# Attention with a quantised gate on one chip: six x buffers, V by pairs of heads, fillers placed by ScalarE's time, transposes by DMA, and the Wk cast on VectorE and POOL

## What was changed

- x has six load buffers in the first part instead of four (the two `x2` buffers are shared). Weights Wv and Wq are loaded in two pieces each (columns 0 to 127, then the rest), w8 by itself and last.
- V is computed by pair of heads for a whole chunk (32 matmuls of 128 columns in `pm`), not by tile for all heads (8 of 512 columns). In the first part three V groups and one q group are made, instead of eight V tiles and one q group.
- The pairs of chunks 7, 1 and 0 are mixed at the end. `on` has four buffers.
- Fillers are placed by a model of the times of TensorE and ScalarE inside `Plan`, not by a credit for each iteration.
- x quantised is transposed by a DMA on SyncE's queue, not by TensorE into `pm` and a copy by VectorE; the two quantising operations (`pq`) move from VectorE to POOL, and VectorE's small operations on `amx` become two.
- The cast of Wk goes from ScalarE and POOL to VectorE and POOL, after the first two tiles are normalised; the first `kk` waits for each quarter by itself. ScalarE runs one dummy exponential ahead of its work.
- The swapped copies of q for chunks 4 to 7, 1 and 0 go into dead parts of `xnT` instead of the three `qS` buffers.

```diff
-NON = 3
+NON = 4
 NQS = 3
+NX = 6
-QAHEAD = 4
-NV1 = 8
-ORDER = (2, 3, 4, 5, 6, 7, 1, 0)
+PAIRS = [(c, P) for c in (2, 3, 4, 5, 6) for P in range(4)] + [
+    (7, 0), (1, 0), (1, 1), (0, 0), (7, 1), (1, 2), (0, 1), (7, 2), (1, 3), (0, 2), (0, 3), (7, 3)]
+EARLY = {16: ("v", 0, 0), 20: ("v", 1, 0), 24: ("q", 2, 0), 28: ("v", 2, 0)}
...
 # first_part
-        for e in (("load", 0), ("load", 1), ("wk",), ("load", 2), ("load", 3), ("stats", 0),
-                  ("stats", 1), ("cast",), ("norm", 0), ("norm", 1), ("stats", 2), ("tr", 0)):
+        for e in (("load", 0), ("load", 1), ("wk",), ("load", 2), ("load", 3), ("load", 4), ("load", 5),
+                  ("stats", 0), ("norm", 0), ("stats", 1), ("norm", 1), ("cast", 0), ("tr", 0),
+                  ("cast", 1), ("stats", 2), ("tr", 1), ("stats", 3)):
...
-            if i == 5:
-                add(("wv",))
-            if i == 12:
-                add(("wq",))
+            for at, w in ((6, ("wv", 0)), (12, ("wq", 0)), (23, ("wv", 1)), (26, ("wq", 1)), (29, ("w8",)),
+                          (10, ("cst",))):
+                if i == at:
+                    add(w)
...
-            if i + 4 < NT:
-                add(("load", i + 4))
-            if i + 3 < NT:
-                add(("stats", i + 3))
+            if i + NX < NT:
+                add(("load", i + NX))
+            if i + 4 < NT:
+                add(("stats", i + 4))
...
 # second_part: a model of the times decides where a filler goes
+            for unit in (0, 1):
+                u = 2 * n + unit
+                st["pe"] = max(st["pe"], A.get(u - 3, 0.0) + 0.15) + (0.12 if diag and unit else 0.225)
+                st["act"] = max(st["act"], st["pe"] + 0.27) + ((0.81, 0.38)[unit] if diag else 0.915)
+                A[u] = st["act"]
...
+            credit = min(credit + pace(n), 9.0)
+            while todo or st["open"]:
+                start = max(st["pe"], st["bank"]) if st["open"] is None else st["pe"]
+                if start + 0.2165 > A[2 * n] + FILL:
+                    if credit < 1.0 or start > st["pe"] + 0.4:
+                        break
+                    credit -= 1.0
+                if not advance():
                     break
...
 # sync_program
+            elif e[0] == "xt":
+                n = plan.at(*e)
+                s.wait_ge(s_pq, n + 1)
+                if n >= 2:
+                    s.wait_ge(s_bank, plan.bank("f", prepared[n - 2]) + 1)
+                s.dma_start_transpose(out=xqT[n % 2][:], in_=xqb[:]).then_inc(s_xq[n % 2], 16)
...
 # pool_program
+            elif e[0] == "pq":
+                i, n = e[1], plan.at(*e)
+                g.wait_ge(s_pmx, 3 * n + 3)
+                g.tensor_scalar(x2[n % 2][:], x2[n % 2][:], qinv[:, i:i + 1], MAGIC,
+                                ALU.mult, ALU.add).then_inc(s_pq1, 1)
+                g.wait_ge(s_pq1, n + 1)
+                if n >= 1:
+                    g.wait_ge(s_xq[(n - 1) % 2], 16 * ((n - 1) // 2 + 1))
+                g.tensor_scalar_sub(xqb[:], x2[n % 2][:], MAGIC).then_inc(s_pq, 1)
...
 # vector_program
+            if e[0] == "cast":
+                j = 2 * e[1]
+                v.wait_ge(s_wk[j], 16)
+                v.tensor_copy(Wk[:, 2 * j:2 * j + 2, :], staged(j)).then_inc(s_wkc[0], 1)
...
-            elif e[0] == "xt":
-                i, n, b = e[1], plan.at(*e), plan.bank(*e)
-                v.wait_ge(s_bank, b + 1)
-                v.tensor_copy(xqT[n % 2][:], pm[:].bitcast(BF16).rearrange(
-                    "p (k f) -> p k f", k=8)).then_inc(s_free, 1)
...
 # tensor_program
+        def value(bank, c, P, j, k):
+            return t.matmul(bank[:, 128 * j:128 * j + 128], xnT[:, c, k, 128 * j:128 * j + 128],
+                            Wv[:, k, 128 * P:128 * P + 128], start=(k == 0), stop=(k == 7))
...
-            elif e[0] == "xt":
-                n, b = plan.at(*e), plan.bank(*e)
-                pv = pm[:].bitcast(BF16)
-                bank_free(b)
-                t.wait_ge(s_pq, n + 1)
-                for k in range(8):
-                    ins = t.transpose(pv[:, 128 * k:128 * k + 128],
-                                      xqb[:, 128 * k:128 * k + 128], idb[:])
-                ins.then_inc(s_bank, 1)
```

More of the change, by code:

```diff
@@ L87, in first_part @@
                 add(("norm", i + 2))
[L88 to L91, removed]
+            if last:
+                add(("ev",) + last)
+                if last[0] == "q":
+                    add(("swap",) + last[1:])
+            last = EARLY.get(i)
+            if last:
+                add(("ea",) + last)
+            if i + NX < NT:
+                add(("load", i + NX))
             if i + 4 < NT:
-                add(("load", i + 4))
@@ L94, in first_part, with groups @@
-            if i + 3 < NT:
-                add(("stats", i + 3))
+                add(("stats", i + 4))
+        if last:
+            add(("ev",) + last)
         add(("scat", NT - 1))
[L97 to L102, removed]
+    def groups(self):
+        index, early = self.index, set(EARLY.values())
         groups = []
[L104 to L110, removed]
-            for j in range(4):
[L112 to L128, removed]
@@ new lines, in groups @@
+        first = {}
+        for c, P in PAIRS:
+            first.setdefault(c, index[c, 2 * P, 0])
+        chunks = list(first)
+        for c, P in PAIRS:
+            at = index[c, 2 * P, 0]
+            gate = self.gate_due(c) - 20
+            groups.append((min(at - 4, gate), 1, ("q", c, P)))
+            for b in range(c + 1) if c == FIRST else (c,) if c > FIRST else ():
+                groups.append((min(at + b, gate) if b == c else at + b, 0, ("v", b, P)))
+        for c in chunks:
+            for j in range(4):
+                groups.append((self.gate_due(c) - 19 + 4 * j, 2, ("f", 4 * c + j)))
@@ L130, in second_part, with gate_due @@
+        groups = [g for g in groups if g[2] not in early]
+        return sorted(groups)
+    def gate_due(self, c):
+        m = self.pair[c, 0]
+        if m + NON < len(PAIRS):
+            c1, P1 = PAIRS[m + NON]
+            return self.index[c1, 2 * P1, c1]
+        return len(self.its) - 10
     def second_part(self):
@@ L132, in second_part @@
         N = len(its)
[L133 to L145, removed]
-                seq.append(item[1])
[L147 to L184, removed]
@@ L186, in ready @@
-        def ready(m):
-            c = order[m][0]
-            return all(4 * c + j in gated for j in range(4))
-        def leave(m):
[L191 to L195, removed]
+        groups = self.groups()
+        todo = [g[2] for g in groups]
+        due = {g[2]: g[0] for g in groups}
+        tiles = [g[1] for g in todo if g[0] == "f"]
+        done = set(EARLY.values())
+        out_at, sc_of = set(), {c: 0 for c in range(8)}
@@ new lines, in second_part, with emit @@
+        waiting, pend, later, timed = [], [], [], []
+        st = {"pe": 0.0, "bank": 0.0, "open": None, "k": 0, "n": 0, "act": 0.0, "prep": 0, "fdone": 0}
+        A = {}
+        ready = {}
+        gated = set()
+        stage = {}
+        def emit(upto):
+            while True:
+                items = [x for x in timed if x[0] <= upto]
+                if not items:
+                    return
+                item = min(items, key=lambda x: x[0])
+                timed.remove(item)
+                when, e = item
+                if (e[0] == "xt" and tiles.index(e[1]) >= st["fdone"] + 2
+                        or e[0] == "pq" and tiles.index(e[1]) > stage.get("xts", 0)):
+                    timed.append((upto + 0.5, e))
+                    continue
+                seq.append(e)
+                when = max(when, upto - 1.0)
+                if e[0] == "pl":
+                    timed.append((when + 7.0, ("pn", e[1])))
+                elif e[0] == "pn":
+                    timed.append((when + 3.5, ("pm", e[1])))
+                elif e[0] == "pm":
+                    timed.append((max(when + 2.5, stage.get("xt", 0.0) + 4.0), ("pq", e[1])))
+                elif e[0] == "pq":
+                    stage["pq"] = when
+                    stage["n"] = stage.get("n", 0) + 1
+                    timed.append((when + 3.5, ("xt", e[1])))
+                    prepare(when + 3.5)
+                elif e[0] == "xt":
+                    stage["xt"] = when
+                    stage["xts"] = stage.get("xts", 0) + 1
+                    ready[e[1]] = when + 4.2
+                elif e[0] == "st" and e[1] + 2 < len(PAIRS):
+                    seq.append(("res", e[1] + 2))
@@ new lines, in prepare, with free @@
+        def prepare(when):
+            n = st["prep"]
+            if n < len(tiles) and stage.get("n", 0) >= n - 1 and st["fdone"] >= n - 3:
+                timed.append((when, ("pl", tiles[n])))
+                st["prep"] += 1
+        def free(g):
+            kind = g[0]
+            if kind == "f":
+                c = g[1] // 4
```

(210 more changed lines are left out.)

245 lines of the change are left out of this document (120 added, 125 removed).

## The computation

```python
xn  = _layernorm(x, axis=-1)                        # x: (4, 4096, 1024) f32
qkv = einsum('bsd,de->bse', xn, qkv_weights)        # 16 heads of 64
a   = softmax(causal(q @ k.T / sqrt(64)))
s   = heads(a @ v)
# gate: one int8 scale for each row
x_scale = maximum(amax(abs(xn)), 1e-6) / 127
x_q     = clip(round(xn / x_scale), -128, 127)
y       = (x_q @ weight_q.T) * x_scale * weight_scale + bias
out     = x + s * silu(y)
```

## Baseline

| what | before |
|---|---|
| median of 3 runs | 716.48 us (715.28 to 727.94) |
| the profiled execution, time of the slowest core | 716.71 us |
| its span on core 3, the slowest | 715.2 us (cores 705.5 to 715.2) |
| PE (TensorE) busy | 610.0 us (85%) |
| ACT (ScalarE) busy | 576.2 us (81%) |
| DVE (VectorE) busy | 379.1 us (53%) |
| POOL busy | 161.9 us (23%) |
| exponentials, 576 on ScalarE | 500.6 us, 1,014 ns each |

### One profiled run, no edit

The page is one execution under the profiler, slowest core; times in us unless marked ns, Lnnn a source line. Parts: engine busy times, 40 slices in busy tenths (PEclk is TensorE's granted clock), DMA queues, the critical chain, the costliest instruction groups (busy, mean ns, idle before and its releaser), DMA issues.

```text
span 715.2 us, 20389 instructions; the slowest of 8 cores (705.5 to 715.2 us)
## 1 busy us (share of the span) xinstructions
PE 610.0 (85%) x7680; PEld 331.0 (46%) x7680; DVE 379.1 (53%) x793; ACT 576.2 (81%) x683; POOL 161.9 (23%) x204
## 2 busy tenths in 40 slices
PE   0877799887787989999999999889988999898893
PEld 0766677433333444444444444444434444344342
DVE  1656565157536753664267433564256578842465
ACT  3454466366677989999999999999979999899783
POOL 2233232012211231122112211122113222420122
PEclk9999999999999999999999999999989999999996
DMA  8579941211033023402321023110322222210234
GB/s 236 178 155 207 280 153 67 74 60 46 11 116 118 25 57 90 123 2 62 81 83 46 2 82 95 48 46 2 87 71 81 69 86 88 76 31 17 69 103 126
DMA packets 52863, 61.64 MB, mean 86 GB/s; under 512 B 3360, under 2 KB 43296, under 8 KB 52768
## 3 DMA queue, kind: packets, MB, share of 16 engines
q1 hardware_dynamic: 49216, 56.64, 26.3%
q0 software_dynamic: 3120, 3.15, 3.1%
q10 hardware_dynamic: 432, 0.56, 0.4%
HBM read 49.32 MB, written 8.39 MB: 81 GB/s over the span
## 4 chain that ended last, share of the span: by engine, by line
PE 53%; ACT 13%; DVE 12%; issue 11%; DMA 6%; POOL 3%; SPq 1%; DVEq 1%; POOLq 0%; ACTq 0%
PE sT L720 14%; PE O L745 13%; ACT eT L602 11%; PE pm L662 5%; PE pm L694 5%; PE sT L638 5%; DMA xst<-x 5%; PE pm L682 5%; PE pm L672 2%; PE sT L651 2%; DMA x<-x 2%; DVE amx L488 2%; DVE on L552 1%; DVE bnst L473 1%; ACT th L594 1%
## 5 line engine op out<-in xcount | busy, mean ns | idle before, releaser
L602 ACT ACTIVATE eT<-sT 128x1024 bf16<-128x1024 f32 (+1 forms) x576 | 500.6, 1014 | 59.5 <-PE sT L720 58.4
L745 PEld LDWEIGHTS O<-v_aug,eT 128*128 128x128 bf16 x4224 | 147.3, 99 | 108.5 <-issue 106.3
L745 PE MATMUL O<-v_aug,eT 128*128 128x65 bf16 x4224 | 181.7, 196 | 15.9 <-DVE on L552 8.8
L720 PE MATMUL sT<-qS,kT 64*128 64x512 bf16 (+1 forms) x576 | 181.1, 370 | 6.8 <-ACT eT L602 5.9
L720 PE MATMUL sT<-xnT,kT 64*128 64x512 bf16 (+3 forms) x528 | 167.5, 370 | 11.8 <-ACT eT L602 10.0
L458 POOL TENSOR_TENSOR z<-z,biaB 128x512 f32<-128x512 f32 x32 | 41.0, 1281 | 172.0 <-DVE z L526 172.0
L682 PE MATMUL pm<-xnT,Wq 128*128 128x512 bf16 x256 | 72.1, 388 | 6.9 <-DVE v_aug L517 5.0
L463 POOL TENSOR_TENSOR on<-on,xres 128x512 f32<-128x512 f32 x32 | 41.6, 1301 | 158.0 <-DVE on L560 153.3
L720 PEld LDWEIGHTS sT<-qS,kT 64*128 64x128 bf16 x576 | 42.8, 93 | 70.6 <-issue 68.5
L694 PE MATMUL pm<-w8s,xqT 128*128 128x512 bf16 x256 | 72.2, 386 | 2.6 <-DVE xqT L508 2.6
L720 PEld LDWEIGHTS sT<-xnT,kT 64*128 64x128 bf16 x528 | 40.2, 93 | 70.6 <-issue 66.4
(11 more groups left out here) (50 smaller groups left out, 469.0 us busy)
## 6 DMA issues: line engine op xcount, KB each, us to landing
xst<-x SPq DMA_DIRECT2D x32, 512.0 KB, 4.3
x<-x SPq DMA_DIRECT2D x32, 512.0 KB, 3.6
xres<-xr SPq DMA_DIRECT2D x32, 256.0 KB, 3.7
out<-on SPq DMA_DIRECT2D x32, 256.0 KB, 2.5
qS<-xnT SPq DMA_DIRECT2D x56, 64.0 KB, 2.1
Wq<-wk SPq DMA_DIRECT2D x2, 512.0 KB, 9.9
w8s<-wk SPq DMA_DIRECT2D x2, 512.0 KB, 11.4
Wv<-wv POOLq DMA_DIRECT2D x1, 1024.0 KB, 20.7
```

The costliest lines, as they stand in the source:

```text
L602: a.activation(eT[u % NE][:, span], sT[u % 3][:, span], AF.Exp).then_inc(s_exp, 1)
L720: ins = t.matmul(sT[u % 3][:, at:at + 512 - q0], kT[64 * up:64 * up + 64, h, 2 * s + unit, :], rhs[64 * up:64 * up + 64, q0:512], start=Tr ...
L745: ins = t.matmul(O[:, 65 * it:65 * it + 65], eT[(2 * n + blk // 2) % NE][:, o:o + 128], v_aug[:, 4 * s + blk, h, :], start=(s == 0 and blk ...
```

## Expected

The prediction took normalising, transposing and multiplying by Wk to bound the kernel up to about 150 us, then ScalarE's exponentials. First part 123, ScalarE's work 506 and its idle time 37 summed to 666 us, between 648 and 692.

## On the chip

Run time went down by 6.4%.

| what | before | after |
|---|---|---|
| median | 716.46 us (4 runs) | 669.85 us (669.36 to 672.24, 4 runs) |
| ratio | 1 | 0.9361 (95% interval 0.9331 to 0.9391) |
| profiled execution, slowest core | 716.71 us | 672.24 us |
| its span, core 3 | 715.2 us | 670.7 us (cores 662.3 to 670.7) |
| first exponential starts | 133.9 us | 113.1 us |

What follows compares the result with a forecast made beforehand.

Steps and rivals of the forecast that it cites:

- the end of the first part: Normalising, transposing and multiplying by Wk, up to about 150 us before: predicted to end near 123 us instead of 150.
- ScalarE's work behind it: From about 150 us on: ScalarE's exponentials set the pace, busy 505.8 us in all, entering the sum as 506.
- its idle time there: ScalarE after the first part: idle time predicted to fall to 37 us instead of 59.
- the failed step: Second part, before 250 us: ScalarE's idle time predicted to fall from 25 to about 14 us.
- the group term: First part, TensorE: five V or q groups of 1.83 us leave, saving 9 us.
- the load term: First part, two chain waits on x loads of 10.6 and 10.0 us: 16 of those 20.6 us counted as saved.
- The cast's 2 us: First part: the changed Wk cast was predicted to save perhaps 2 us.
- five smaller: First part: weights fetched in five smaller, later pieces, with six x buffers, let loads run ahead; 16 us together.
- Middle and end: Second part after 250 us: ScalarE's idle time falls from 20 to 15 us, then from 15 to 8 at the end.
- The feared rival: Second part: DMA transposes and POOL steps delay SyncE's queue, 1.8 us at 32 tiles, 58 us back, 724 us; slower: 0.03.

## Afterwards

### Why the prediction was nearly right, and which of its terms missed

The main cause of the gain: TensorE keeps ScalarE's exponentials waiting for less time (idle 48.0 us instead of 69.4 behind the first one), and the exponentials start 20.8 us sooner. In the mean of eight cores it is 47.2 instead of 67.6 us, and 23.7 us sooner. Both come from TensorE: it no longer stands while x is loaded, and it has less and better-placed work between scores.

- **The total.** Forecast were 666 us (648 to 692), and measured 669.85. The forecast was a sum: the end of the first part (123 us), ScalarE's work behind it (506) and its idle time there (37). On the profiled core the same sum is 117.4 + 505.7 + 47.6 = 670.7 us. Two of its terms are off in opposite directions, by 5.6 and 10.6 us, so that the total is nearer than its parts. That is in part luck and in part one misplaced boundary, told below as the failed step.
- **What sets the pace.** Forecast was that ScalarE's 505.8 us of work after 150 us stays and only its idle time moves. That holds. Behind the first exponential ScalarE is busy 511.9 us before and 509.6 after.
- **The first part.** It was to end 27 us sooner: 16 us for loads of x that hold nothing up any more, 9 for five groups of V and q fewer on TensorE, 2 for the moved cast of Wk. Counted from the first exponential, it ended 20.8 us sooner on the profiled core and 23.7 in the mean of eight, so the sum was 3 to 6 us too large. From the `kk` (the product of a tile with Wk) of the third tile to the first exponential, TensorE stands 2.1 us instead of 15.2 in that mean, 13.1 less, and works 10.8 us less, of which five groups of 1.83 us would be 9.2. So the group term fits, and the load term was 16 for a measured 13 (11 on the profiled core). It was not tested alone that fewer groups early bring the 9.2 us. The cast's 2 us are not seen: the first `kk` starts at 14.1 instead of 19.4 us, but the third at 26.7 instead of 26.5. With only the buffers put back to four the start is 11.5 us later in the mean (9.5 on the slowest core) and the total 10.3; with the weights again whole and early it is 4.1 us later and the total 1.8, within the intervals. Of the "five smaller" pieces only those of Wv and Wq are smaller; w8 stayed at 1,024 KB and only came later.
- **The failed step.** The prediction put ScalarE's idle time up to 250 us at 14 us, down from 25. It measured 28.0. The changed kernel has as much work of ScalarE left at 117.4 us as the kernel before had at 150; 132.6 us pass from there to 250 us, and ScalarE is busy 104.6 of them. The step began its count at 150 us, where the kernel before already had its first exponentials 16 us behind it and had idled 10 us between them (busy 6.1 of 16.1 us). Those 10 us stood in the first part of the forecast and so seemed to be saved with it. That ramp belongs to the first chunks, which are short of TensorE, and it moved along with the start: it is most of the 10.6 us, and it hides that the start came less early than forecast. Counted from the first exponential in both kernels, the 27 us of earlier start and 22 us of saved idle time that were forecast stand against 20.8 and 21.4 us. Counted from the first exponential to 250 us, idle time fell only from 34.8 to 28.4 us, 6.4 instead of 11, and TensorE is busy 128.1 of 136.9 us there.
- **Middle and end.** Forecast: 20 to 15 us and 15 to 8 us. Measured: 19.9 (250 to 680 us before) to 12.2 (250 to 635 after), and 14.7 (the last 35.2 us) to 7.4 (the last 35.7). Both steps hold. With the last twelve pairs of heads in plain order of chunks ScalarE again idles 15.8 of the last 40.2 us, and 54.4 instead of 47.2 us in all in the mean of eight cores; the total then is 4.4 us above the change, within the intervals.
- **The transposes.** With them back on TensorE the kernel gives back 12.1 us (ratio 0.9530 as against 0.9361), out of 19.4 us of records. The feared rival, a transpose by DMA and slower POOL steps that hold up SyncE's queue for 58 us, did not come: a transpose landed in 3.1 us, and behind the first exponential no DMA ends a wait of TensorE or ScalarE. The Trainium skill, page Advanced Engine Details and Errata, section X-Bar Transpose (TRN2), says that transpose DMAs on this chip are as fast as regular ones; the trace agrees, 256 KB in 3.1 us transposed and 3.3 us for a plain load of the same size. Its issue is dearer: 1.2 us of SyncE's queue, where that load takes 0.5.
- **V by pairs.** With V of all heads made at a chunk's start, and nothing else changed, the kernel takes 11.0 us more: ScalarE waits 46.1 us for scores before 250 us instead of 28.8, and less later. Part of that is the shared PSUM bank, which keeps TensorE waiting 5.4 us between V groups in a row. With fillers spread evenly, by when they are due and not by ScalarE's time, it takes 8.7 us more, all after 250 us. The prediction named both but gave them no sizes of their own.

Six x buffers (10.3 us), transposes by DMA (12.1), V by pairs (11.0) and fillers by ScalarE's time (8.7) are the parts shown to count, and the mixed tail by the traces (7.2 us of idle time). Each was undone alone, so the sum of the four, 42.1 us of 46.6, is no exact account. Quantising put back on VectorE was not tried, so what that move alone brings is open.

### What to carry to other kernels

Where a second engine sets the pace, ask of each stretch which engine is short, and move the first engine's work out of the stretch in which it is short: the same TensorE work at another time was worth 11 us here. Count idle time from the first instruction of the pacing engine, not from a round number, since its ramp moves along when its start does. The length of a wait in the chain is not what it costs: with four x buffers the chain stood 23.7 us on loads, but TensorE worked for 17.2 of them, and the start came 9.5 us later.

Compare all cores before a single one: the later weight pieces look worth 1.2 us of the start on the slowest cores, and 4.1 us in the mean of eight.

### What the runs showed of the hardware

- Medians by line, for the quantising steps in the changed kernel (POOL) and in the kernel before (VectorE): POOL took 2,768 ns for `x - MAGIC` from 128x1024 f32 to bf16, where VectorE took 694 ns. The step before it, f32 to f32, took 1,119 ns on POOL and 745 on VectorE. The Trainium skill, page GPSIMD Engine Reference, section Engine selection, has operations of one input at roughly line rate there. The f32 step is at 1.5 times VectorE's time and the one that writes bf16 at 4.0 times; here the measurement decides. A plain copy of 128x1024 from f32 to bf16 took 1,040 ns on POOL and 693 on VectorE, so the type of the output alone does not explain the 4.0; what does is open.
- With the transposes on the DMA queue, packets under 512 B rose from 3,360 to 39,232, and between 150 and 250 us the DMA share from 0.22 to 0.47, at 101 instead of 64 GB/s. With the transposes back on TensorE it was 0.26 at 73 GB/s.
- One break of TensorE in the first part of the changed kernel cost more than its length. On core 3 it stood for 3.1 us, and in the next 4.3 us its granted clock was 0.50, the 1.2 GHz level, so that one `kk` took 3.55 us instead of 1.87. The Trainium skill, page TensorE: Matmul & The Clock Gate, Part 1, says that the gate follows how busy the array has lately been; the trace agrees. Cores 1, 2 and 7 of the same execution had no such break: from the third tile's `kk` to the first exponential they took 80.1 us, core 3 86.1, so 3.1 us of standing cost 6.0. What caused the break is not known. The windows of core 3:

```profile
50.00:55.90 5.90, 5.90 (x99) 4.98 (x94) 3.91 (x8) 3.83 (x6) 3.31 (x8) 1.00 0.97 192
55.90:59.00 3.10, 0.00 (x1) 0.00 (x0) 1.50 (x3) 1.56 (x2) 0.77 (x2) 0.83 0.96 318
59.00:63.30 4.30, 4.28 (x39) 3.20 (x39) 2.09 (x4) 0.00 (x0) 1.07 (x4) 0.50 1.16 283
63.30:67.00 3.70, 3.70 (x50) 3.09 (x51) 2.09 (x4) 2.23 (x3) 0.46 (x2) 0.80 0.66 122
```

- The first exponential of the changed kernel started between 106.5 and 113.1 us on the eight cores of one execution, and between 105.7 and 113.1 us with the four other kernels whose first part is the same, so a single core places that start to some 6 us only. The means of eight cores of these five agree within 1.7 us (107.7 to 109.4).
